# Feed-forwards: a due operation between the two neighbour terms on VectorE, and the norm's small operations spread out

**Profile.** The page is one execution under the profiler, slowest core; times in us unless marked ns, Lnnn a source line. Parts: engine busy times, 40 slices in busy tenths (PEclk is TensorE's granted clock), DMA queues, the critical chain, the costliest instruction groups (busy, mean ns, idle before and its releaser), DMA issues.

```text
span 2824.0 us, 38498 instructions; the slowest of 8 cores (2807.1 to 2824.0 us)
## 1 busy us (share of the span) xinstructions
PE 2404.1 (85%) x10996; PEld 1039.6 (37%) x10996; DVE 1828.9 (65%) x2791; ACT 1685.0 (60%) x2108; POOL 297.5 (11%) x259
## 2 busy tenths in 40 slices
PE   0556788996899999999999877468888999999999
PEld 0222233442333444444443323223333444444444
DVE  4586958783387778787788702488777852455545
ACT  3987958564315666666666772577676743145542
POOL 1000101000210100100000106111010002200000
PEclk9887989998999999999999999799999999999999
DMA  9557661447411101111101133623335283422433
GB/s 305 148 166 226 210 176 58 149 91 215 113 16 23 31 17 31 28 20 31 28 12 24 43 71 123 177 77 107 104 124 150 86 246 72 75 53 57 92 84 90
DMA packets 260953, 278.60 MB, mean 99 GB/s; under 512 B 173136, under 2 KB 176592, under 8 KB 260752
## 3 DMA queue, kind: packets, MB, share of 16 engines
q1 hardware_dynamic: 230608, 252.01, 31.4%
q0 software_dynamic: 29392, 23.80, 5.3%
q10 hardware_dynamic: 752, 0.33, 0.1%
HBM read 206.60 MB, written 39.98 MB: 87 GB/s over the span
## 4 chain that ended last, share of the span: by engine, by line
PE 58%; DVE 12%; DMA 10%; issue 9%; ACT 8%; SPq 1%; POOL 1%; DVEq 0%; ACTq 0%; POOLq 0%
PE fb L587 11%; PE aups L1626 8%; PE apps L1680 6%; PE asps L1664 6%; PE lb L2385 6%; PE fb L544 5%; PE ajps L1597 3%; PE lb L2407 3%; DVE fbig L799 3%; DVE amx L1750 2%; PE lb L2332 2%; DMA fbig<-wq 2%; DMA fbig<-w1h 1%; ACT fbig L1131 1%; DVE facc L817 1%
## 5 line engine op out<-in xcount | busy, mean ns | idle before, releaser
L1750 DVE TENSOR_REDUCE amx<-aups 128x1 f32<-128x512 f32 x1024 | 659.6, 686 | 166.1 <-PE aups L1626 162.0
L1862 ACT ACTIVATE aet<-asps 128x1024 bf16<-128x1024 f32 x512 | 521.0, 1023 | 230.9 <-PE asps L1664 228.6
L544 PE MATMUL fb<-fxsc,fw1r 128*128 128x512 bf16 x2048 | 532.4, 400 | 72.3 <-DVE fbig L803 54.8
L587 PE MATMUL fb<-fbig 128*128 128x512 fp8e4 x2048 | 492.9, 389 | 69.5 <-ACT fbig L1160 26.8
L1626 PE MATMUL aups<-ahd 128*128 128x512 bf16 x1024 | 353.9, 379 | 37.7 <-DVE amx L1750 15.0
L544 PEld LDWEIGHTS fb<-fxsc,fw1r 128*128 128x128 fp8e4 x2048 | 204.9, 102 | 350.8 <-issue 151.5
L587 PEld LDWEIGHTS fb<-fbig 128*128 128x128 bf16 x2048 | 203.1, 100 | 326.5 <-issue 102.1
L1680 PE MATMUL apps<-aet,avt 128*65 128x512 bf16 x1024 | 305.8, 380 | 15.3 <-ACT aet L1862 9.9
L1664 PE MATMUL asps<-ahd 128*128 128x512 bf16 x1024 | 305.1, 381 | 7.3 <-DMA ahd<-anmt 6.5
L799 DVE SCALAR_TENSOR_TENSOR fbig<-fb,cw2sb,fbig 128x511 f32<-128x511 f32 x256 | 190.8, 745 | 117.9 <-ACT fbig L1131 116.9
L1131 ACT ACTIVATE fbig<-fb,cbsb,cw2sb 128x512 f32<-128x512 f32 x256 | 197.0, 769 | 100.7 <-PE fb L544 97.3
(11 more groups left out here) (234 smaller groups left out, 2432.1 us busy)
## 6 DMA issues: line engine op xcount, KB each, us to landing
fw2f<-w2h SPq DMA_DIRECT2D x64, 512.0 KB, 5.2
fbig<-wq SPq DMA_DIRECT2D x120, 256.0 KB, 3.2
fw1r<-wq SPq DMA_DIRECT2D x112, 256.0 KB, 2.9
fbig<-w1h SPq DMA_DIRECT2D x32, 512.0 KB, 12.9
axtb<-xa SPq DMA_DIRECT2D x20, 512.0 KB, 6.3
fxt<-x SPq DMA_DIRECT2D x16, 512.0 KB, 10.0
fbig<-x SPq DMA_DIRECT2D x8, 1024.0 KB, 9.1
ahd<-aqkb SPq DMA_DIRECT2D x32, 256.0 KB, 4.6
```

The lines of the kernel that those rows point to most:

```text
L544: m = pe.matmul(ps[:, :], sl[:, o + dc * 128:o + (dc + 1) * 128], xr[:, dc * 512:(dc + 1) * 512], start=(dc == 0), stop=(dc == DC - 1))
L587: m = pe.matmul(FB.bank[4 + tt][:, :], FB.xi2[:, hc * 512 + tt * 128: hc * 512 + (tt + 1) * 128], FB.w2r[H % 4][:, (hc % 4) * 512: (hc % 4 ...
L1750: dve.tensor_reduce(AB.mx[t % 2][:, c:c + 1], AB.ups[hh][:, :], axis=AX.X, op=ALU.max).then_inc(S.p1_v, 1)
L1862: act.activation(AB.et[g % 3][:, :], AB.sps[g % 2][:, :], AF.Exp, scale=0.125).then_inc(S.ex_a, 1)
```

**Starting point.**

| what | value |
|---|---|
| time, median of 3 executions | 2835.72 us (2828.76 to 3042.2) |
| profiled execution: its own time | 2825.53 us |
| span of its slowest core | 2824.0 us |
| PE (matmul) busy | 2404.1 us, 85% of the span |
| VectorE busy | 1828.9 us, 65% |
| ScalarE busy | 1685.0 us, 60% |
| first neighbour term (L799), 256 times | 190.8 us, 745 ns each |
| second neighbour term (L803), 256 times | 191.9 us, 750 ns each |
| running maximum (L817), 120 times | 149.4 us, 1245 ns each |
| scaling to int8 (L894), 128 times | 153.9 us, 1223 ns each |

**Reference program.**

```python
def bit_linear(x, w):
    xq = x + jax.lax.stop_gradient(act_quant(x) - x)      # 127 / max|row|, round, clip
    wq = w + jax.lax.stop_gradient(weight_quant(w) - w)   # 1 / mean|w|, round to -1, 0, 1
    return jnp.einsum('bsd,hd->bsh', xq, wq)

h = bit_linear(x, w1)                       # (4096 hidden) <- (1024)
h = depthwise_conv1d(h.transpose(0, 2, 1), conv_w, conv_b)   # 3 taps along the tokens
h = h.transpose(0, 2, 1)
h = jax.nn.silu(h)
return bit_linear(h, w2)                    # (1024) <- (4096 hidden)

# layer 0
x = x + 0.5 * ffn(layernorm(x)); x = x + attn(layernorm(x)); x = x + 0.5 * ffn(layernorm(x))
```

**Change tried.**

`conv` is split into `conv_a` (first neighbour term, with a semaphore of its own, `ca_v`) and `conv_b` (second neighbour term, which counts `cv_v` once). In a block VectorE issues `conv_a`, then what else is due (a running maximum, a scaling to int8, a quantization of weights, a reduction or small operations of the norm), and then `conv_b`. In blocks for which `paired` holds, the next block's `conv_a` stands between the two. The norm's `ln_var` and `ln_scale` are split into single operations, dealt out over several blocks; ScalarE's square root for the norm comes one or two blocks later, and counts in the same semaphore as the sums. The diff, cut (the split of `ln_scale` is like that of `ln_var`, and the waits on `ln_a` change from `4 * P` to `5 * P`, those on `cv_v` from `2 * n` to `n`):

```diff
@@ -123,6 +122,7 @@
     S.q2_v = sem("s_q2_v")
     S.w1_p = sem("s_w1_p")
     S.ev_a = sem("s_ev_a")
+    S.ca_v = sem("s_ca_v")
     S.cv_v = sem("s_cv_v")
     S.si_a = sem("s_si_a")
     S.y_a = sem("s_y_a")
@@ -204,7 +204,7 @@
     def q_upto(f, s, hc):
         if s == 1:
             return 0 if hc < 3 else min(16, hc - 2, 3 + (hc - 3) // 2)
-        return 8 + min(8, max(0, (hc + 2) // 3)) if hc >= 0 else 8
+        return 8 + min(8, (hc + 1 + hc % 2) // 3) if hc >= 0 else 8
 
     def g_upto(hc):
         return 0 if hc < 0 else min(32, hc + 2)
@@ -685,24 +685,38 @@
         o = 32 * ((4 * f + q) % 2) + 4 * k
         return FB.st[:, o:o + 4]
 
-    def ln_var(dve, f, q):
+    def ln_mean(dve, f, q):
         P = 4 * f + q
-        b0 = 14 * P
-        dve.wait_ge(S.ln_a, 4 * P + 4)
+        dve.wait_ge(S.ln_a, 5 * P + 4)
         dve.tensor_scalar(f_lc(f, q, 2), f_lc(f, q, 0), 1.0 / D, None, ALU.mult
                           ).then_inc(S.ln_v, 1)
-        dve.wait_ge(S.ln_v, b0 + 1)
+
+    def ln_mean_sq(dve, f, q):
+        dve.wait_ge(S.ln_v, 14 * (4 * f + q) + 1)
         dve.tensor_tensor(f_lc(f, q, 3), f_lc(f, q, 2), f_lc(f, q, 2), ALU.mult
                           ).then_inc(S.ln_v, 1)
...
@@ -791,15 +819,18 @@
                               1.0, -1.0, ALU.min, ALU.max, saturate=False
                               ).then_inc(S.q2_v, 1)
 
-        def conv(q, hc):
-            n = n_w1(f, q, hc)
+        def conv_a(q, hc):
             ps = ring_bank("w", q, hc)
             y = f_y(q, hc)
-            dve.wait_ge(S.ev_a, n)
+            dve.wait_ge(S.ev_a, n_w1(f, q, hc))
             dve.scalar_tensor_tensor(
                 y[:, 0:511], ps[:, 1:512], cw2_sb[:, 3 * hc + 2:3 * hc + 3],
-                y[:, 0:511], ALU.mult, ALU.add).then_inc(S.cv_v, 1)
-            dve.wait_ge(S.cv_v, 2 * n - 1)
+                y[:, 0:511], ALU.mult, ALU.add).then_inc(S.ca_v, 1)
+
+        def conv_b(q, hc):
+            ps = ring_bank("w", q, hc)
+            y = f_y(q, hc)
+            dve.wait_ge(S.ca_v, n_w1(f, q, hc))
             dve.scalar_tensor_tensor(
                 y[:, 1:512], ps[:, 0:511], cw2_sb[:, 3 * hc:3 * hc + 1],
                 y[:, 1:512], ALU.mult, ALU.add).then_inc(S.cv_v, 1)
@@ -918,6 +949,17 @@
                                          ALU.mult, ALU.add
                                          ).then_inc(S.o_v, 1)
 
+        def paired(s, hc):
+            if s == 0:
+                return not first and (hc < 4 or hc in (5, 7, 11) or
+                                      (hc > 20 and hc % 2 == 1)) and hc < 31
+            if s == 1:
+                return not first and hc < 3
+            if hc % 2 == 0:
+                return hc < 4
+            return hc in (3, 25, 27, 29) or \
+                hc in (9, 15, 21) and s == 3
+
         halo_dve(dve, f)
         if first:
             ln_var(dve, 0, 0)
@@ -937,14 +979,41 @@
             for k in range(4):
                 w1_quant(k)
         for hc in range(HC):
+            if not (hc > 0 and paired(0, hc - 1)):
+                conv_a(0, hc)
+            if paired(0, hc):
+                conv_a(0, hc + 1)
             if first and hc + 4 < HC:
                 w1_quant(hc + 4)
-            conv(0, hc)
+            if hc == 8:
+                ln_mean(dve, f, 1)
+            if hc == 9:
+                ln_var_raw(dve, f, 1)
+            if hc == 10:
+                ln_var_inv(dve, f, 1)
+            if hc % 2 == 0 and hc >= 4:
+                amax(0, hc // 2 - 2)
+            if hc == 19:
+                ln_max_inv(dve, f, 1)
+                ln_step(dve, f, 1)
+            if hc in (13, 15, 17):
+                ln_amax(dve, f, 1, (13, 15, 17).index(hc))
+            if hc == 18:
+                ln_normed_max(dve, f, 1)
             for k in w2_sums_at(hc) if first else ():
                 if k % 2 == 1:
                     w2_abs(k)
-            if hc % 2 == 0 and hc >= 4:
-                amax(0, hc // 2 - 2)
+            conv_b(0, hc)
+            if hc == 8:
+                ln_mean_sq(dve, f, 1)
+            if hc == 9:
+                ln_var_eps(dve, f, 1)
+            if hc == 17:
+                ln_amax(dve, f, 1, 3)
+            if hc == 18:
+                ln_clipped_max(dve, f, 1)
+            if hc == 19:
+                ln_factor(dve, f, 1)
             if first and hc == 28:
                 dve.wait_ge(S.ab_a, 32)
                 dve.wait_ge(S.ab_v, 32)
@@ -952,12 +1021,6 @@
                 dve.wait_ge(S.wm_v, 7)
                 dve.tensor_scalar(wst[:, 10:11], wst[:, 8:9], 0.5 / 127.0,
                                   None, ALU.mult).then_inc(S.wm_v, 1)
-            if hc == 9:
-                ln_var(dve, f, 1)
-            if hc in (13, 15, 17, 19):
-                ln_amax(dve, f, 1, (hc - 13) // 2)
-            if hc == 19:
-                ln_scale(dve, f, 1)
         edges()
         amax(0, 14)
         edge_max()
@@ -968,25 +1031,52 @@
             gen = first and s == 1
             if s <= 3:
                 for hc in range(HC):
+                    if hc == 31:
+                        if gen:
+                            w2_quant(31)
+                        evict(p, 0)
+                    if not (hc > 0 and paired(s, hc - 1)):
+                        conv_a(s, hc)
+                    if paired(s, hc):
+                        conv_a(s, hc + 1)
                     for k in range(g_upto(hc - 2), g_upto(hc - 1)) \
-                            if gen else ():
+                            if gen and hc < 31 else ():
                         w2_quant(k)
-                    if hc == 31:
-                        evict(p, 0)
-                    conv(s, hc)
+                    if s == 1 and hc == 2:
+                        chain_scale(0)
+                    if s < 3 and hc == 10:
+                        ln_mean(dve, f, s + 1)
+                    if s < 3 and hc == 11:
+                        ln_var_raw(dve, f, s + 1)
+                    if s < 3 and hc == 12:
+                        ln_var_inv(dve, f, s + 1)
+                    if s < 3 and hc == 18:
+                        ln_normed_max(dve, f, s + 1)
+                    if s < 3 and hc == 19:
+                        ln_max_inv(dve, f, s + 1)
                     if hc % 2 == 0 and hc >= 4:
                         amax(s, hc // 2 - 2)
-                    if s == 1 and hc == 2:
-                        chain_scale(0)
+                    if hc == 31:
+                        amax(s, 14)
+                    if s < 3 and hc == 15:
+                        ln_amax(dve, f, s + 1, 1)
                     for hp in range(q_upto(f, s, hc - 1), q_upto(f, s, hc)):
                         quant(p, hp)
+                    conv_b(s, hc)
+                    if s < 3 and hc == 10:
+                        ln_mean_sq(dve, f, s + 1)
                     if s < 3 and hc == 11:
-                        ln_var(dve, f, s + 1)
-                    if s < 3 and hc in (14, 16, 18, 20):
-                        ln_amax(dve, f, s + 1, (hc - 14) // 2)
+                        ln_var_eps(dve, f, s + 1)
+                    if s < 3 and hc in (14, 16):
+                        ln_amax(dve, f, s + 1, hc - 14)
+                    if s < 3 and hc == 17:
+                        ln_amax(dve, f, s + 1, 3)
+                    if s < 3 and hc == 18:
+                        ln_clipped_max(dve, f, s + 1)
+                    if s < 3 and hc == 19:
+                        ln_step(dve, f, s + 1)
                     if s < 3 and hc == 20:
-                        ln_scale(dve, f, s + 1)
-                amax(s, 14)
+                        ln_factor(dve, f, s + 1)
                 amax(s, 15)
                 chain_max(s)
                 chain_scale(s)
@@ -1135,7 +1225,7 @@
 
         def silu(q, hp):
             y = f_ypair(q, hp)
-            act.wait_ge(S.cv_v, 2 * n_w1(f, q, 2 * hp + 1))
+            act.wait_ge(S.cv_v, n_w1(f, q, 2 * hp + 1))
             act.activation(y, y, AF.Silu).then_inc(S.si_a, 1)
 
         def absolute(q, hp):
@@ -1230,7 +1320,7 @@
                     if s < 3:
                         if hc in (2, 4, 6, 8):
                             ln_sums(act, f, s + 1, hc // 2 - 1)
-                        if hc == 12:
+                        if hc == 14:
                             ln_rstd(act, f, s + 1)
                         if hc in (21, 24, 27, 30):
                             ln_quant(act, f, s + 1, (hc - 21) // 3)
```

More of the change, by code:

```diff
@@ L99, in build_program @@
     S.ln_v = sem("s_ln_v")
-    S.ln_r = sem("s_ln_r")
     S.ln_g = sem("s_ln_g")
@@ L197, in ring_free @@
         if g[0] == "w":
-            eng.wait_ge(S.cv_v, 2 * n_w1(f, g[1], g[2]))
+            eng.wait_ge(S.cv_v, n_w1(f, g[1], g[2]))
         elif g[0] == "a":
@@ L686, in f_lc, with ln_var_raw @@
         return FB.st[:, o:o + 4]
-    def ln_var(dve, f, q):
+    def ln_mean(dve, f, q):
         P = 4 * f + q
-        b0 = 14 * P
-        dve.wait_ge(S.ln_a, 4 * P + 4)
```

(50 more changed lines are left out.)

**Predicted.** The prediction took VectorE to set the pace, with PE waiting on second neighbour terms, except in the PE-bound last passes. Savings of 20 and 2 us less 4 us give 18 us, from about 2831 to 2813 us, range 2797 to 2831 us.

**Outcome.** Slower: a run takes 0.68% more time than it did.

| | before | after |
|---|---|---|
| time, median | 2837.07 us | 2855.48 us |
| ratio after / before | | 1.0068, 95% interval 1.0047 to 1.0088 |
| profiled execution: time / span of its slowest core | 2825.53 / 2824.0 us | 2853.25 / 2851.6 us |
| VectorE busy | 1828.9 us | 1803.3 us |
| first neighbour term: VectorE's wait for the middle tap ahead of it | 116.9 us | 205.1 us |

A forecast was written before the change was run, and what follows sets the result against it.

The forecast's parts named there:

- any independent operation between the two terms saves 0.17 us, and the pairs have no price of their own: VectorE, both feed-forwards: an independent operation between the neighbour terms turns a 0.84 us step into 0.67 us; no term for pairs.
- VectorE sets the pace in about 120 blocks, which saves 20 us: Of the 192 blocks outside the two last passes, about 120 are paced by VectorE, each saving 0.17 us: 20 us.
- Spreading the norm's small operations adds 2 us: VectorE, norm: spreading its dependent small operations saves an estimated 2 us more, its rows not counted one by one.
- A longer hold of the PSUM bank costs 4 us: Both feed-forwards: a 1.2 us operation ahead of the second term holds its PSUM bank longer, taking back 4 us.
- at the strongest, the maxima cost 31 us and the time is 2850 us: Rival, two first passes: even blocks' maxima hold the bank longer, losing 31 us against some 12 gained elsewhere; no separate chance.
- The stage in which each feed-forward computes its last quarter is bound by PE: The two last passes, 64 of 256 blocks: PE is the limit, so nothing on VectorE can help there.

**Why the prediction was wrong.**

The forecast was 2813 us, 18 us faster than the kernel before; the measured time was 2855.48 us, 0.68% slower.

**The main cause.** In 45 of the 256 blocks the change puts the next block's first neighbour term ahead of the block's own second term; call this pairing. In 44 of the 45, on the slowest core, VectorE sat idle until that term's input, ScalarE's middle tap, was there, while the block's own second term could have run. SiLU of the block waits for the second term, and the next middle tap stands behind SiLU, so the two engines hold each other up. With the pairing taken out of the changed kernel and all else kept, it took 2828.23 us instead of 2855.48, 0.9969 of the kernel before. The pairing alone, put into the kernel before, gave 1.0086. With ScalarE making the next block's middle tap earlier in the second feed-forward's first stage only, that stage fell from 104.0 to 93.3 us with its pairs kept; the kernel before had 94.5 us.

**The step that failed: any independent operation between the two terms saves 0.17 us, and the pairs have no price of their own.** The size of the step was right: a start comes 0.66 to 0.67 us behind a term's start if the operation is independent, in the trace after, against 0.84 to 0.85 us between the two terms before. What failed is that the forecast took every operation put there for one whose inputs are ready. Its sum has no term for the pairs, neither with a number nor with a reason for nothing, and counts the next block's first term like a maximum or a quantization. That term is independent of this block, but depends on a middle tap that ScalarE was just making: in one pair of the second feed-forward's first stage, VectorE waited 0.86 us for it to save 0.17 us, and the next middle taps came 3.33 us apart where they had been 1.91 us apart. Over the program the pairing cost about 27 us (2855.48 against 2828.23 us). The trace before gave a warning: VectorE had waited 116.9 us for middle taps ahead of first terms, and on the slowest core, in 29 of the very 45 blocks, the next block's first term had to wait for its tap even behind the second term.

**VectorE sets the pace in about 120 blocks, which saves 20 us.** This term was mis-sized. The kernel before, with only due operations between the terms and neither pairs nor the norm's operations spread, took 2827.61 us, 0.9957 of its time, a gain of about 12 us. In the changed kernel without pairs, the gap ahead of the second term was 21 us less than before the change and VectorE's busy time 22 us less, but its wait for middle taps was 60 us more: VectorE mostly came earlier to taps that were not there yet. The forecast read the pace from VectorE's share beside PE's and left ScalarE's out. In the second feed-forward's first stage before, 95.2 us on the slowest core, VectorE was busy 74.5 us and ScalarE 74.7 us. That ScalarE was the next limit is read from these shares and waits; no run made ScalarE's work shorter.

**Spreading the norm's small operations adds 2 us.** Not seen: the two kernels without pairs, with the spreading (0.9969) and without it (0.9957), can't be told apart.

**A longer hold of the PSUM bank costs 4 us; at the strongest, the maxima cost 31 us and the time is 2850 us.** That rival's number came close to the measured time by luck, for its mechanism did not come true: with the maxima between the terms and no pairs the kernel was faster. PE did wait longer for banks, 121.0 us against 106.8 us, and 112.4 us with everything but the pairs. But in the four stages that lost time ScalarE sat idle ahead of its middle taps as long as before (36.8 against 36.6 us on the slowest cores), so later products are not what held it up; PE's longer wait goes with the pairs, which alone gave 122.8 us. How much of the 4 us is real no run tells apart.

**The stage in which each feed-forward computes its last quarter is bound by PE.** Right: with 9 pairs each, these two stages still took 81.2 us to their last middle tap, although SiLU waited 19.6 us for second terms in each and next to nothing before.

What stays open: the stages with pairs hold 20.0 of the 27.2 us between the two profiled executions' mean spans. The measured ratio, 0.68%, is about 19 us, so these stages hold all of it. The other 7 us lie behind the last middle tap of each feed-forward, 4.9 us behind the first and 2.0 us behind the second. The kernel without pairs, which is faster, shows 3.0 and 0.9 us there as well, and the profiled execution of the kernel before, 2825.53 us, was faster than any of its 22 later ones (2826.89 us and up). What makes these 7 us the trace does not show.

**What to carry to other kernels.**

When an operation is put between two dependent ones to hide their gap, take one whose inputs were ready long ago. An operation of the next block is independent, but its input may not be there: on an engine that runs a fixed list it then makes a block that could be finished wait for a later one, and through whoever waits for the finished block it can close a loop between two engines. Before counting saved time on one engine, look at what it waits for right behind the saved step: here the idle time ahead of the first term named ScalarE. And do not add up waits over a whole program as a cost: nearly half of SiLU's longer waits, 39 of 87 us, lay in two stages that took as long as before.

**What the runs showed of the hardware.**

A neighbour term on VectorE takes 0.75 us. The second term, which must wait for the first, starts 0.84 to 0.85 us behind the first one's start; an operation that need not wait for the one ahead starts 0.66 to 0.67 us behind its start, before it has ended. A dependent step between two such operations therefore costs about 0.18 us more, a quarter of the operation. The Trainium skill, page "VectorE: DVE Perf Modes", section "Rules for kernel authors", advises for chained operations to minimize their count, not the semaphores, as the flush of the pipeline comes regardless. In these traces the order counts as well as the number: with the same operations, and in the kernel without pairs an independent one between the two terms in 204 of the 256 blocks, VectorE's busy time, overlaps counted once, fell from 1828.9 to 1806.6 us, and the idle time ahead of the second term from 27.0 to 5.8 us. So the flush is not paid alike by every step here, and the measurement decides.

Time saved on VectorE need not shorten a stage: in the first stage of the first feed-forward, which has no pairs, its busy time fell from 109.3 to 106.6 us on the slowest cores, and the stage took 134.6 us before and 134.7 us after.
